# SyncE's queue in the chunk attention: the load of x one step sooner, ahead of the store

## Chip, cores and metric

The kernel runs on one core of a Trainium2 chip. The metric is the device time of one execution in microseconds (us), the median of several runs; lower is better. The five engines named below are TensorE (PE in the profile, with its weight loads as PEld), VectorE (DVE), ScalarE (ACT), GpSimd (POOL) and SyncE (SP), which here only issues DMAs.

## What is computed

The program is a network of two post-norm layers on 4096 tokens of width 256, all in float32: a long convolution, a mixture of experts, a chunk attention, and two layers of window attention with a gated feed-forward. The change lies in the third part, the chunk attention. Cut to what matters, with 16 heads of 16 numbers and chunks of 64 tokens:

```
qkv = (x @ W_qkv) -> q, k, v per head and chunk
attn = softmax(q k^T * scale + causal mask inside the chunk)
out_local = attn @ v
cum_k, cum_v = sums of the per-chunk means of k and v over all chunks before
cross = sigmoid(q . cum_k * scale)
out = out_local + cross * cum_v * 0.5
x = layernorm(x + out @ W_out)
```

## The kernel before

The tokens are cut into 32 tiles of 128 rows (two chunks each). A tile's x is 128 x 256 floats, 128 KB. `chunk_attention` (from line 967) keeps two buffers of everything that crosses tiles, named by the parity `u` of the tile. It is written as one instruction list for each engine, with counting semaphores between them: `wait(engine, count, t)` holds that engine's queue until the step named by `count` is done for tile `t`. `tile_pairs` runs tiles 0 and 1 written out, tiles 2 to 29 in a loop of two tiles a turn, and tiles 30 and 31 written out.

What the engines do in the body of tile `t`, in the order of their queues (line of the work in brackets):

- TensorE: transpose the output of tile t-2 (`turn_o`, L1372); project q and k of tile t+1 (`project`, L1353); project the output of t-2 (`project_out`, L1380); transpose x of tile t+2 (`turn_x`, L1345), for which it waits on `x_loaded[u]`; project v of t+1 (`project_v`, L1363); transpose the probabilities of t (L1419); scores of t+1 (`score`, L1393); values of t (L1431); gate arguments of t+1 (L1404).
- VectorE: mask, maximum and subtraction on the scores of t (L1271, L1275, L1277); spread k of t+1 (`spread_k`, `kx`, L1243); reciprocals and outputs of t-1 (L1285 to L1299); residual and statistics of t-2 (`statistics`, L1256 to L1263); sum of both parts of t-1 (L1306). `statistics` reads `ps_y`, which lies in one PSUM bank with the v projection, so it waits for `v_ps` of the next projection of v too: that is, for `project_v` of t+1, which stands behind `turn_x` of t+2 on TensorE.
- GpSimd: from the variance of t-2 to the scale and shift of its normalisation (`row_factor`, L1126 to L1130).
- ScalarE: copies out of PSUM (oT L1177, v L1169, q L1158, xT L1153, pT L1192), the exponentials (L1187, L1182), and last the normalised rows `y` of t-2 (L1199).
- SyncE: the load of x for t+2 (L1053), once `turn_x` of tile t has freed the buffer; `load_before`, two broadcast loads of earlier sums (L1080); `load_res`, x once more for the residual (L1057), once the residual of t-2 is done; and the store of `y` of t-2 (L1075), once ScalarE has made it.

SyncE's queue is in order, so what stands behind a wait in it waits too. The load of x(t+2) is the first thing in the body of tile t, so it stands right behind the store of y(t-3).

Of the kernel before, what the change touches and what calls it, by code (L numbers as in the profile page):

```python
# [17 lines left out]
TILES = TOKENS // P  # L18
# [24 lines left out]
def wait(engine, count, tile, k=None):  # L43
    engine.wait_ge(count.sem, count.at(tile, k))
# [27 lines left out]
def tile_pairs(engine, pairs, body):  # L72

    for u in (0, 1):
        body(u, u, 0, True)
    with engine.Fori(1, pairs - 1) as i:  # L80
        for u in (0, 1):
            body(i * 2 + u, u, i, True)
    for u in (0, 1):
        body(2 * (pairs - 1) + u, u, pairs - 1, u == 0)
# [882 lines left out]
def chunk_attention(nc, x_in, x_out, w_qkv_dram, w_out_dram, ident_dram, causal_dram, head_mask_dram, prefix_dram,  # L967
                    cum_v_dram, pair_dram, pads, prefetch=None):

    with ExitStack() as stack:  # L970
# [60 lines left out]
        xT_ps, xT_sb, qk_ps, qT_sb, v_ps, v_sb = c("xT_ps"), c("xT_sb"), c("qk_ps"), c("qT_sb"), c("v_ps"), c("v_sb")  # L1031
# [10 lines left out]
        def before(t, n):  # L1042
            return isinstance(t, int) and t < n

        def beyond(t):
            return isinstance(t, int) and t >= TILES

        with nc.Block() as block:

            @block.sync  # L1050
            def _(sp):
                def load(t, u):
                    sp.dma_start(x[u][:, :], x_in[bass.ds(t * P + 1, P), :]).then_inc(x_loaded[u], DMA)  # L1053

                def load_res(t, u):
                    wait(sp, res_done, t - 2)
                    sp.dma_start(x_res[u][:, :], x_in[bass.ds(t * P + 1, P), :]).then_inc(res_loaded[u], DMA)  # L1057

                for u in (0, 1):
                    sp.sem_inc(y_stored[u], DMA)  # L1060
                sp.dma_start(prefix[:, :], prefix_dram).then_inc(prefix_in, DMA)
                for u in (0, 1):
                    load(u, u)
                for dst, src in ((ident[:, :], ident_dram), (causal[:, :], causal_dram),
                                 (head_mask[:, :], head_mask_dram),
                                 (v_pairs[0][:, :, :, :], pair_dram), (v_pairs[1][:, :, :, :], pair_dram),
                                 (w_qkv[:, :, :], w_qkv_dram.rearrange("(k p) n -> p k n", p=P)),
                                 (w_out[:, :, :], w_out_dram.rearrange("(k p) n -> p k n", p=P))):
                    sp.dma_start(dst, src).then_inc(in_sem, DMA)
                if prefetch:  # L1070
                    prefetch(sp)

                def store(t, u):
                    wait(sp, y_done, t)
                    sp.dma_start(x_out[bass.ds(t * P + 1, P), :], y[u][:, :]).then_inc(y_stored[u], DMA)  # L1075

                def load_before(t, u):
                    wait(sp, crossed, t - 2)
                    for ch in range(CH):
                        sp.dma_start(before_v[u][ch * CHUNK:(ch + 1) * CHUNK, :],  # L1080
                                     cum_v_dram[bass.ds(t * CH + ch, 1), :].to_broadcast([CHUNK, DIM]))\
                            .then_inc(before_loaded[u], DMA)

                sp.wait_ge(cum_v_sb, 1)
                sp.dma_start(cum_v_dram, cum_v[:, :]).then_inc(cum_v_stored, DMA)
                sp.wait_ge(cum_v_stored, DMA)

                def tile(t, u, i, more):
                    if not beyond(t + 2):
                        wait(sp, xT_ps, t)  # L1090
                        load(t + 2, u)
                    load_before(t, u)
                    load_res(t, u)
                    if not before(t, 2):
                        store(t - 2, u)

                tile_pairs(sp, TILES // 2, tile)
                for u in (0, 1):
                    store(TILES - 2 + u, u)
                for u in (0, 1):  # L1100
                    sp.wait_ge(y_stored[u], DMA * (TILES // 2 + 1))
# [1648 lines left out]
```

## Time and profile before

| | us |
|---|---|
| median of 3 runs | 3081.97 |
| lowest and highest run | 3080.13, 3083.39 |
| the profiled execution, its own time | 3082.12 |
| its span, first to last instruction | 3080.3 |
| busy TensorE, of the span | 2657.3 (86%) |
| busy VectorE, of the span | 1576.1 (51%) |
| busy ScalarE, of the span | 1144.0 (37%) |

Busy shares are means over all stages of the network. The chunk attention is a short stage of it: SyncE issues its first load at 1164.25 us of the span and the window attention's first at 1459.52 us. In the rows further on, the times at the left are microseconds from the start of the span; what stands in square brackets at the end of a row of the timeline is how long the engine sat idle before it, and who released it.

### The profile page before, as it was taken

Reading aid. Unit: us, or ns where it says so; the run is one execution under the profiler, and the core shown is the slowest. Engines: PE = TensorE matmul, PEld = TensorE weight load, DVE = VectorE, ACT = ScalarE, POOL = GpSimd, SP = SyncE. Lnnn points to the kernel's source line nnn. Section 1 sums busy time; section 2 is a strip of 40 time slices with the busy share of each in tenths; the row PEclk is TensorE's granted clock in tenths of the full one; section 3 lists DMA queues with packets and bytes.
Section 4 is the critical chain, followed back from the end, with each engine's and each line's share of the span. In section 5 each row is a group of like instructions: output and inputs, shape, how many; then the busy total and the mean of one; then the engine's idle time right before and its main releaser. Section 6 shows DMA issues by size and latency. Waiting matters only on the chain. (4 is left out here: it accounts for less than half of the span.)

```text
span 3080.3 us, 61053 instructions
## 1 busy us (share of the span) xinstructions
PE 2657.3 (86%) x20086; PEld 1924.0 (62%) x20087; DVE 1576.1 (51%) x4355; ACT 1144.0 (37%) x2676; POOL 577.2 (19%) x551
## 2 busy tenths in 40 slices
PE   3877785899999947997899999789979999996998
PEld 1446675899999935776555555555645555553655
DVE  4765563211111155997677777533337777773343
ACT  1660031122222224554555556411125665552111
POOL 0000030122222200111222222111112222221221
PEclk9998995799999978999999999989989999998999
DMA  2007725355555553221211111111121111111211
GB/s 59 28 24 239 225 86 168 118 185 182 177 185 178 181 172 104 63 63 60 81 52 56 56 53 51 52 56 52 34 73 56 49 53 53 56 51 51 65 55 38
DMA packets 237812, 280.25 MB, mean 91 GB/s; under 512 B 21931, under 2 KB 211716, under 8 KB 237575
## 3 DMA queue, kind: packets, MB, share of 16 engines
q1 hardware_dynamic: 213884, 241.00, 24.6%
q10 hardware_dynamic: 16906, 18.88, 2.0%
q0 software_dynamic: 6912, 18.88, 1.9%
q8 instruction: 72, 1.18, 0.1%
q14 instruction: 38, 0.30, 0.0%
HBM read 238.03 MB, written 40.67 MB: 90 GB/s over the span
## 5 line engine op out<-in xcount | busy, mean ns | idle before, releaser
L272 POOL TENSOR_TENSOR win_inv_norm<-win_norm,win_minus_half 128x8 f32<-128x8 f32 x128 | 236.0, 1863 | 728.0 <-DVE win_norm L395 728.0
L310 ACT ACTIVATE win_probs<-win_masked,win_bias,win_inv_norm 128x256 f32<-128x256 f32 x512 | 303.2, 596 | 90.6 <-DVE win_bias L424 90.6
L2435 PEld LDWEIGHTS expert_ps_h<-expert_xT,first_high 128*128 128x128 f32 x2304 | 270.5, 193 | 5.6 <-issue 2.0
L2435 PE MATMUL expert_ps_h<-expert_xT,first_high 128*128 128x128 f32 x2304 | 271.1, 276 | 1.4 <-DVE expert_xT L2399 0.8
L2454 PE MATMUL expert_ps_y<-first_low,expert_hT 128*128 x1152 | 260.4, 379 | 0.0
L418 DVE CUSTOM_DVE_ANT_0 win_masked<-win_ps_s,win_mask 128x256 f32<-128x256 f32 x512 | 196.4, 421 | 119.8 <-issue 97.0
L495 PE MATMUL win_ps_qk<-last_w_qkv,win_hT 128*128 128x512 f32 x512 | 254.6, 621 | 1.1 <-issue 1.1
L2454 PEld LDWEIGHTS expert_ps_y<-first_low,expert_hT 128*128 128x128 f32 x1152 | 213.3, 190 | 26.1
L2387 ACT ACTIVATE expert_hT<-expert_ps_h 128x512 f32<-128x512 f32 x144 | 86.1, 598 | 283.4 <-PE expert_ps_h L2435 283.4
L950 PE MATMUL ffn_ps_y<-last_w_down,ffn_hidden 128*128 128x256 f32 x768 | 174.4, 381 | 5.5 <-DVE ffn_hidden L885 5.5
L940 PE MATMUL ffn_ps_a<-ffn_hT,last_w_up 128*128 128x512 f32 (+1 forms) x384 | 178.2, 593 | 0.0
L950 PEld LDWEIGHTS ffn_ps_y<-last_w_down,ffn_hidden 128*128 128x128 f32 x768 | 143.7, 190 | 36.6 <-DVE ffn_hidden L885 11.1
L885 DVE SCALAR_TENSOR_TENSOR ffn_hidden<-ffn_ps_a,ffn_bias_up,ffn_act_g 128x512 f32<-128x512 f32 x96 | 71.8, 748 | 182.2 <-ACT ffn_act_g L820 182.2
L2399 DVE COPY expert_xT<-expert_ps_x 128x256 f32<-128x256 f32 x72 | 30.6, 425 | 255.2 <-PE expert_ps_x L2424 255.2
L820 ACT ACTIVATE ffn_act_g<-ffn_ps_g,ffn_bias_up 128x512 f32<-128x512 f32 x80 | 55.0, 687 | 285.3 <-PE ffn_ps_a L940 285.3
L550 PE MATMUL win_ps_T<-win_ident,win_probs 128*128 128x128 f32 x1024 | 159.9, 279 | 0.0
L535 PE MATMUL win_ps_s<-win_kT,win_qT 64*128 64x256 f32 x1024 | 148.1, 408 | 11.4 <-DVE win_top L418 10.6
L940 PE MATMUL ffn_ps_g<-ffn_hT,last_w_up 128*128 128x512 f32 x320 | 154.1, 605 | 3.6 <-ACT ffn_hT L805 3.6
L317 ACT COPY win_pT<-win_ps_T 128x512 f32<-128x512 f32 x256 | 148.4, 580 | 21.7 <-PE win_ps_T L550 21.6
L550 PEld LDWEIGHTS win_ps_T<-win_ident,win_probs 128*128 128x128 f32 x1024 | 116.4, 141 | 59.3 <-issue 49.0
L495 PEld LDWEIGHTS win_ps_qk<-last_w_qkv,win_hT 128*128 128x128 f32 x512 | 89.9, 195 | 89.3 <-issue 89.3
L2410 DVE COPY expert_y<-expert_ps_y 128x256 f32<-128x256 f32 x72 | 30.6, 425 | 217.8 <-PE expert_ps_y L2454 217.8
(266 smaller groups left out, 4841.3 us busy)
## 6 DMA issues: line engine op xcount, KB each, us to landing
first_high<-expert_up SPq DMA_DIRECT2D x72, 1024.0 KB, 5.1
first_low<-taps_by_start SPq DMA_DIRECT2D x32, 576.0 KB, 5.4
first_low<-taps_by_start ACTq DMA_DIRECT2D x32, 576.0 KB, 4.9
win_inv_wide<-inv_rows SPq DMA_DIRECT2D x128, 128.0 KB, 2.9
first_low<-expert_down SPq DMA_DIRECT2D x8, 1024.0 KB
first_low<-out_rows SPq DMA_DIRECT2D x16, 512.0 KB, 8.8
win_rot<-rotary SPq DMA_DIRECT2D x64, 128.0 KB, 2.1
inner<-win_y SPq DMA_DIRECT2D x64, 128.0 KB, 1.7
```

What stands on the lines that cost most here:

```text
L272: pool.tensor_tensor(inv_norm[u][:, a, :], norm2[:, a, :], minus_half[:, :], ALU.pow)\
L310: act.activation(probs[:, p % 2, j, :], masked[:, p % 2, j, :], ACT.Exp, bias=bias[:, p, j:j + 1], scale=inv_norm[u][:, 0, h:h + 1], accum ...
L317: act.copy(pT[:, p, :, :], ps_T[:, p % 2, :, :]).then_inc(pT_sb.sem, 1)
L418: dve.tensor_tensor_reduce(out=masked[:, p % 2, j, :], in0=ps_s[:, j, p % 2, :], in1=mask[:, which, :, :].rearrange("p a k -> p (a k)"), s ...
L495: mm = pe.matmul(ps_qk[:, a, :], hT[u][:, k, :], w_qkv[:, k, a * INNER:(a + 1) * INNER], start=(k == 0), stop=(k == KT - 1))
L535: mm = pe.matmul(ps_s[:, j, p % 2, :], qT[half, p, :], kT[half, p, :, :].rearrange("d a k -> d (a k)"), start=True, stop=True)
L550: mm = pe.transpose(ps_T[:, p % 2, n, :], probs[:, p % 2, n // 2, (n % 2) * P:(n % 2 + 1) * P], ident[:, :])
L940: mm = pe.matmul(bank[0:m, f % 2, :], w_up[:, k, cols:cols + m], hT[:, k, :], start=(k == 0), stop=(k == KT - 1))
L950: mm = pe.matmul(ps_y[:, b, (n % 2) * DIM:(n % 2 + 1) * DIM], hidden[:, f, n * P:(n + 1) * P], w_down[:, f, :], start=(f == 0), stop=(f == ...
L2387: act.activation(hT[u][:, 4 * n:4 * n + 4, :], ps_h[:, u, n, :].rearrange("p (f t) -> p f t", f=4), ACT.Gelu)\
L2435: mm = pe.matmul(ps_h[:, u, n, f * P:(f + 1) * P], w_up[u][:, k, cols], xT[u][:, k, :], start=(k == 0), stop=(k == KT - 1))
L2454: mm = pe.matmul(ps_y[:, u, 0:DIM], hT[u][:, f, :], w_down[:, bass.ds((expert * FT + f) * DIM, DIM)], start=(f == 0), stop=(f == FT - 1))
```

## The change

In the body of tile t SyncE now issues `load_before(t)`, `load_res(t)`, then the load of x for t+3 into the other buffer (after `turn_x` of t+1), and then the store of y(t-2). The load of x(2) is taken out ahead of the first tile. Put on a line, the queue goes from "... store(t-3), x(t+2), before(t), res(t), store(t-2) ..." to "... x(t+2), store(t-3), before(t), res(t), x(t+3), store(t-2) ...". No DMA is added or dropped. The loop on SyncE's queue now covers tiles 2 to 27, and tiles 28 to 31 are written out; the other engines keep their loops.

```
-                def tile(t, u, i, more):
-                    if not beyond(t + 2):
-                        wait(sp, xT_ps, t)
-                        load(t + 2, u)
+                wait(sp, xT_ps, 0)
+                load(2, 0)
+
+                def tile(t, u):
                     load_before(t, u)
                     load_res(t, u)
+                    if not beyond(t + 3):
+                        wait(sp, xT_ps, t + 1)
+                        load(t + 3, 1 - u)
                     if not before(t, 2):
                         store(t - 2, u)
 
-                tile_pairs(sp, TILES // 2, tile)
+                for u in (0, 1):
+                    tile(u, u)
+                with sp.Fori(1, TILES // 2 - 2) as i:
+                    for u in (0, 1):
+                        tile(i * 2 + u, u)
+                for t in range(TILES - 4, TILES):
+                    tile(t, t % 2)
```

## Rows read from the trace of the kernel before

**Rows 1.** Busy time by engine in two stretches: the 27 tiles, and one tile after.

```profile
core 0: us, PE busy (x) PEld busy (x) DVE busy (x) ACT busy (x) POOL busy (x), PEclk, DMA share, GB/s
1208.32:1432.66 224.34, 205.77 (x2477) 168.67 (x2474) 203.23 (x433) 128.76 (x324) 35.04 (x109) 1.00 0.21 64
1432.66:1440.34 7.68, 7.68 (x112) 6.66 (x110) 7.41 (x17) 4.38 (x11) 1.02 (x5) 1.00 0.17 49
```

**Rows 2.** Waits from 1205 to 1432: us in total, times, longest; then SyncE's.

```profile
PE chunk_ps_T L1345 <- DMA chunk_x<-stage: 18.4, 27, 1.0
...
DVE chunk_res L1256 <- PE chunk_ps_vy L1363: 9.6, 14, 0.8
...
DVE chunk_scores L1271 <- PE chunk_ps_s L1393: 3.7, 13, 0.3
...
SPq L1075 <- ACT chunk_y L1199: 73.2, 27, 2.8
SPq L1057 <- DVE chunk_res L1256: 66.6, 28, 6.2
```

**Rows 3.** Timeline over one tile from the load of x: the ring of waits.

```profile
1301.73 0.36 SPq L1075 DMA_DIRECT2D stage<-chunk_y  x1
...
1302.78 0.34 SPq L1053 DMA_DIRECT2D chunk_x<-stage  x1
...
1304.78 0.44 PE L1345 MATMUL chunk_ps_T<-chunk_ident,chunk_x 128*128 128x128 f32 x2 [0.81 <-DMA chunk_x<-stage]
...
1305.05 1.03 PE L1363 MATMUL chunk_ps_vy<-chunk_w_qkv,chunk_xT 128*128 128x256 f32 x4
...
1306.44 0.42 DVE L1256 TENSOR_TENSOR chunk_res<-chunk_ps_vy,chunk_x_res 128x256 f32<-128x256 f32 x1 [0.63 <-PE chunk_ps_vy L1363]
...
1307.05 0.34 SPq L1057 DMA_DIRECT2D chunk_x_res<-stage  x1
...
1307.58 0.15 DVE L1263 TENSOR_SCALAR chunk_var_eps<-chunk_mean_var 128x1 f32<-128x1 f32 x1
...
1307.90 0.62 POOL L1126 TENSOR_TENSOR chunk_rstd<-chunk_var_eps,chunk_minus_half 128x1 f32<-128x1 f32 x1 [7.05 <-DVE chunk_var_eps L1263]
...
1308.86 0.19 POOL L1130 TENSOR_TENSOR chunk_shift<-chunk_mean_rstd,chunk_minus_one 128x1 f32<-128x1 f32 x1
...
1309.38 0.60 ACT L1199 ACTIVATE chunk_y<-chunk_res,chunk_shift,chunk_rstd 128x256 f32<-128x256 f32 x1
...
1310.14 1.08 ACT L1169 COPY chunk_v_pairs<-chunk_ps_vy 64x128 f32<-64x128 f32 x4
1310.17 0.36 SPq L1075 DMA_DIRECT2D stage<-chunk_y  x1
...
1310.80 0.34 SPq L1053 DMA_DIRECT2D chunk_x<-stage  x1
...
1311.32 1.10 PE L1380 MATMUL chunk_ps_vy<-chunk_w_out,chunk_oT 128*128 128x256 f32 x4
...
1312.85 0.44 PE L1345 MATMUL chunk_ps_T<-chunk_ident,chunk_x 128*128 128x128 f32 x2 [0.42 <-DMA chunk_x<-stage]
...
1314.24 0.42 DVE L1256 TENSOR_TENSOR chunk_res<-chunk_ps_vy,chunk_x_res 128x256 f32<-128x256 f32 x1
```

**Rows 4.** VectorE's first instruction of tiles 3, 30 and 31, from the timeline.

```profile
1208.32 1.22 DVE L1271 TENSOR_TENSOR chunk_scores<-chunk_ps_s,chunk_causal 128x1024 f32<-128x1024 f32 x1
...
1432.66 1.23 DVE L1271 TENSOR_TENSOR chunk_scores<-chunk_ps_s,chunk_causal 128x1024 f32<-128x1024 f32 x1 [0.20 <-PE chunk_ps_s L1393]
...
1440.34 1.22 DVE L1271 TENSOR_TENSOR chunk_scores<-chunk_ps_s,chunk_causal 128x1024 f32<-128x1024 f32 x1
```

**Rows 5.** VectorE at its loop's end: the branch's last step, the next scores.

```profile
L80 DVEq FUSED_REGOPS  x1: 63/63/63, 1299.3 to 1299.3; - x1
...
1299.71 1.23 DVE L1271 TENSOR_TENSOR chunk_scores<-chunk_ps_s,chunk_causal 128x1024 f32<-128x1024 f32 x1 [0.29 <-PE chunk_ps_s L1393]
```

**Rows 6.** Issue to landing of the loads of line 1053: min, median, max.

```profile
DMA to landing us min/median/max: 1.9/2.1/2.4
```

## The prediction

> **What bounds the kernel now.** The change touches one stage, so the whole-kernel shares say little, and I looked at the stage alone. I first read VectorE's first instruction of each tile in the timeline: tile 3 begins at 1208.32 and tile 30 at 1432.66 [rows 4], so 27 tiles take 224.34 us, 8.31 us each. They are the tiles that matter: the queue's order of x(2), x(3) and x(4) is the same before and after, and x(5) to x(31), the 27 loads that move, are wanted by TensorE in the bodies of tiles 3 to 29. Next, the busy time of that stretch: 205.77 us for TensorE and 203.23 for VectorE, 7.62 and 7.53 us a tile; ScalarE 128.76, 4.77 a tile; clock 1.00 throughout [rows 1]. Nobody is full, and two engines nearly are, so the cause must be a wait. The list of waits names it: TensorE stood 18.4 us in 27 waits for the data of x; VectorE stood 9.6 us for the v projection before its residual and 3.7 us for the scores [rows 2]. SyncE has time to spare: it waits 73.2 us for y and 66.6 us for the residual.
>
> The timeline shows why x is late: the load is a link of a ring [rows 3]. I followed one turn of it from the load at 1302.78 to the next at 1310.80. The data release TensorE after 2.00 us; the projection of v starts 0.27 later; the residual 1.39 after that (VectorE idle 0.63); the variance 1.14; GpSimd 0.32; shift 0.96; y 0.52; the store 0.79; and the next load stands 0.63 behind the store. The sum is 8.02 us. In the other parity store to load takes 1.05 (1301.73 to 1302.78), the turn of SyncE's loop lying between; that makes 8.44, and the mean of the two, 8.23, is near the 8.31 of a tile. So the store of an old tile, which waits for y, holds back the load of a new one, though the two share no data. That is the ring the change cuts.
>
> **The change part by part.** *What is issued.* The same DMAs; none is added. Two more tiles are written out on SyncE in place of one turn of its loop: nothing, since SyncE idles 2.7 us a tile for y (73.2 over 27) and 2.4 for the residual (66.6 over 28) [rows 2].
>
> *The load of x, moved up.* It now stands behind the residual's load. That one was issued at 1307.05; two issues in a row were 0.63 apart at 1310.17 and 1310.80, so x would go out at about 1307.7, by my estimate, 3.1 us sooner than 1310.80 [rows 3]. With the median landing of 2.1 [rows 6] it is there at 1309.8. TensorE was ready for it at 1312.43 (1312.85 less its wait of 0.42), 2.6 us later; with a tile half a us shorter some 2.1 us remain. The whole 18.4 us of x waits should therefore go. The added wait, for the transposition of x(t+1), holds nothing: that was done one body earlier, before the residual for which the queue has just waited.
>
> *The store, moved behind that load.* The queue then idles for y anyway, and the issue of x takes 0.6 of the 2.7 us. If the load did hold the store, ScalarE wants that buffer of y only two tiles later. The two broadcast loads go out 0.6 sooner, no longer behind x, and the turn of SyncE's loop (0.42 in the ring above) now falls ahead of them, where nobody waits.
>
> *What becomes of the 18.4 us.* They can't all come back, as VectorE is late next. Lower bound for the case that the ring is cut: only its 9.6 us for the v projection go, the wait that stands behind x. Upper bound: tile 30 is a tile without any load of x, and it took VectorE 7.68 us [rows 1, 4]; 27 such are 207.4 us, 17.0 less than now. TensorE's own busy time would allow 18.6 (224.34 less 205.77), so it binds a little later than VectorE. Between 9.6 and 17.0 I take the named waits of VectorE together, 9.6 + 3.7 = 13.3 us: 211.0 us, 7.82 a tile. It is 0.14 above tile 30's 7.68, as it should be: tile 30 is written out, while each of the 13 turns of VectorE's loop has a branch at its end. The last step of it starts at 1299.3 and the scores at 1299.71 with 0.29 idle [rows 5]; 0.14 over 27 tiles is 3.8 us, or 0.29 a turn.
>
> TensorE's busy rows need a caution: in tile 30 it shows 7.68 of 7.68 busy, more than the mean 7.62 of the tiles before, although it transposes no x there [rows 1]. So part of that busy time is stretched by waiting. The Trainium skill (Trainium Kernel Development and Optimization, "Performance Expectations") says the same: matmul busy time is a bad measure because matmuls are pipelined, and that of weight loads a good one. By the weight loads (168.67 over 27) TensorE would need but 6.25 us a tile, and VectorE's bound of 17.0 would stay the nearer one; by the busy row the two are within 0.2 us of each other.
>
> *Sum.* The stages follow one another, so the gain counts in full: the profiled execution's 3082.12 less 13.3 is 3068.8. That execution lies 0.15 over the median of the runs, 3081.97; the forecast for the median is 3068.7 us.
>
> **The rivals.** *A second ring takes over.* The projection of the output waits for ScalarE's copy of v, which stands behind y on ScalarE. From the variance at 1307.58 over shift, y and v to the projection at 1311.32 is 3.74; to the transposition, ready at 1312.43, 1.11; then 0.27, 1.39 and 1.14 as above: 7.65 us a tile [rows 3]. That is only 0.17 under the 7.82 of the forecast, and y and the copy stand in ScalarE's queue behind other work. Against it: TensorE idled nowhere in the stretch for ScalarE, only for x [rows 2], and with x early the leg to the residual has no longer to wait for it. If its legs grew by 0.45 us in all, a tile would take 8.1 and the gain be 27 x 0.21 = 5.7 us: 3076.3.
>
> *The wait only moves.* If x were not what VectorE's wait hangs on, the time would stay at 3082. For it speaks only that VectorE sits idle in one parity of tiles alone (14 waits of 27); against it, that the ring's legs add up to the tile's length.
>
> *Slower: x behind the residual.* The new order closes a ring of its own: residual of one tile, 0.61 to its neighbour's load, 0.63 to the load of x, 2.1 landing, 0.27, 1.39: 5.0 us to the next residual, against 7.8 to be had. It decides once the landing takes 4.9 us, and costs time against today from 5.4 on; at 5.7 a tile would take 8.6 and the kernel 3090. Two loads of 128 KB then come 0.6 us apart. The Trainium skill (DMA: Bandwidth & Descriptors, "Queues, rings and completion order") has each DMA engine take descriptors in the order of its ring, which speaks for x waiting behind the residual. But in the old order x followed a store of the same size by the same 0.63, and the slowest of 32 landings took 2.4 [rows 6].
>
> *More than forecast.* Both VectorE and TensorE close up to TensorE's 18.4: 3063.7.
>
> **How the numbers follow.** Cut ring with VectorE as the bound, gains of 8.5 to 17: 0.81. Second ring, gains of 3 to 8.5 us: 0.08. No change: 0.05. Slower: 0.03. More than 17: 0.03. A measurement of this kernel can tell about 0.2% (6.2 us) from no change. Faster takes 0.81, 0.03 and 0.04 of the second ring, 0.88; the same 0.04 and 0.05, 0.09; slower 0.03. Range: from the lower bound of a tile, 17.0 off (3065), down to 3064.5 for a run's scatter, up to 8.5 off (3073.5), under the 9.6 of VectorE's first wait by the same scatter. Outside lie 0.03 below and 0.16 above.
>
> **What the profile would show.** Right: no idle time of TensorE before line 1345 in tiles 3 to 29; x issued about 0.6 us after the residual's load, landing still near 2.1; VectorE's wait for the v projection gone and its tiles 7.7 to 7.9 us apart; a remnant before the scores at each turn of the loop; store issues following y as closely as now. Wrong: TensorE idle before line 1380 or 1372 (second ring), VectorE's 9.6 us still there, or landings of x beyond 4 us. Wrong most easily is the size: VectorE and TensorE are so close that each may hold the other for tenths of a us, and each 0.1 us a tile is 2.7 us in all.

## The result, and the profile after

| | us |
|---|---|
| before, median of the 6 runs beside it | 3081.98 (3079.81 to 3088.62) |
| after, median of 6 runs | 3060.40 (3058.90 to 3061.43) |
| after over before | 0.9927, 95% interval 0.9914 to 0.9940 |
| profiled execution after: its time, its span | 3058.90, 3057.1 |

The change makes the kernel 21.6 us faster. The direction was forecast; the size was not: 3060.4 lies under the low end of the range, 3064.5. Timed again beside other runs of before, the changed kernel gave 3064.95 against 3082.40, ratio 0.9947 (0.9931 to 0.9963), 17.5 us. That median lies inside the range, by 0.45 us. So the whole time scatters by some us, and the 27 tiles of the chunk attention that the prediction is about are the better measure. They are read as before [rows 4], from VectorE's first instruction of tile 3 to that of tile 30. The first view after is the busy time by engine in that stretch, and in what follows up to the next stage:

```profile
core 0: us, PE busy (x) PEld busy (x) DVE busy (x) ACT busy (x) POOL busy (x), PEclk, DMA share, GB/s
1204.43:1410.14 205.71, 204.16 (x2487) 170.07 (x2486) 198.96 (x434) 127.26 (x324) 34.82 (x109) 1.00 0.23 69
1410.14:1438.50 28.36, 18.74 (x181) 14.24 (x178) 17.42 (x47) 11.09 (x26) 5.09 (x16) 0.77 0.15 48
```

The 27 tiles take 205.71 us instead of 224.34 [rows 1], 18.6 us less: 7.62 us a tile for 8.31. A second trace of each kernel gives 205.74 and 224.59, 18.9 less. Both are more than the 17.0 at the upper end of the forecast.

In SyncE's timeline of two tiles the load of x (L1053) now follows the residual's load (L1057) by 0.62 us and stands ahead of the store (L1075):

```profile
1302.45 0.35 SPq L1057 DMA_DIRECT2D chunk_x_res<-stage  x1
1303.07 0.33 SPq L1053 DMA_DIRECT2D chunk_x<-stage  x1
1305.27 0.36 SPq L1075 DMA_DIRECT2D stage<-chunk_y  x1
1306.39 1.21 SPq L1080 DMA_DIRECT2D chunk_before_v<-cum_v  x2
1310.17 0.34 SPq L1057 DMA_DIRECT2D chunk_x_res<-stage  x1
1310.80 0.33 SPq L1053 DMA_DIRECT2D chunk_x<-stage  x1
1313.09 0.36 SPq L1075 DMA_DIRECT2D stage<-chunk_y  x1
```

All the waits of [rows 2] for x and for the v projection are gone from the list of 1205 to 1432. Two of the rows that are left and SyncE's two are these. VectorE's wait for a projection falls into the last tiles, behind the 27, as does its only other one in the list:

```profile
ACT chunk_probs L1196 <- DVE chunk_scores L1286: 12.6, 29, 0.9
...
DVE chunk_res L1265 <- PE chunk_ps_vy L1389: 1.4, 1, 1.4
...
SPq L1057 <- DVE chunk_res L1265: 74.2, 29, 3.2
SPq L1075 <- ACT chunk_y L1208: 54.6, 30, 2.5
```

ScalarE now waits for VectorE's scores; in the 27 tiles the list has no wait of VectorE. TensorE's transposition of x and VectorE's rows around it carry no idle time in brackets, against 0.42 to 0.81 and 0.63 in [rows 3]:

```profile
1303.09 0.42 DVE L1315 TENSOR_TENSOR chunk_o<-chunk_o_local,chunk_o_cross 128x256 f32<-128x256 f32 x1
...
1303.58 1.22 DVE L1280 TENSOR_TENSOR chunk_scores<-chunk_ps_s,chunk_causal 128x1024 f32<-128x1024 f32 x1
...
1306.09 1.23 DVE L1286 TENSOR_TENSOR chunk_scores<-chunk_scores,chunk_top 128x1024 f32<-128x1024 f32 x1
...
1307.24 1.28 DVE L1252 TENSOR_TENSOR chunk_kx<-chunk_ps_f,chunk_head_mask 128x512 f32<-128x512 f32 x2
...
1307.35 0.38 PE L1354 MATMUL chunk_ps_T<-chunk_ident,chunk_x 128*128 128x128 f32 x2
...
1309.19 0.41 DVE L1308 TENSOR_TENSOR chunk_o_cross<-chunk_before_v,chunk_cross 128x256 f32<-128x256 f32 x1
...
1309.57 0.42 DVE L1265 TENSOR_TENSOR chunk_res<-chunk_ps_vy,chunk_x_res 128x256 f32<-128x256 f32 x1
...
1310.82 0.42 DVE L1315 TENSOR_TENSOR chunk_o<-chunk_o_local,chunk_o_cross 128x256 f32<-128x256 f32 x1
...
1311.16 1.22 DVE L1280 TENSOR_TENSOR chunk_scores<-chunk_ps_s,chunk_causal 128x1024 f32<-128x1024 f32 x1
...
1318.33 0.43 DVE L1315 TENSOR_TENSOR chunk_o<-chunk_o_local,chunk_o_cross 128x256 f32<-128x256 f32 x1
...
1318.83 1.23 DVE L1280 TENSOR_TENSOR chunk_scores<-chunk_ps_s,chunk_causal 128x1024 f32<-128x1024 f32 x1
```

Here is the size that the prediction missed. A tile is 7.58 us (1303.58 to 1311.16) or, where VectorE's loop turns, 7.67 (1311.16 to 1318.83): both under the 7.82 of the forecast, and the first under the 7.68 that was taken for the floor.

### The profile page after: what moved, and what is told of

It reads as the page before. It is cut to its first block and busy times, and to the rows that moved or that the text cites. A ratio compares the mean times of both kernels' runs of the same rounds, so it can differ in the third digit from the quotient of the medians.

```text
span 3057.1 us, 61041 instructions
## 1 busy us (share of the span) xinstructions
PE 2660.9 (87%) x20086; PEld 1929.7 (63%) x20087; DVE 1571.4 (51%) x4355; ACT 1142.5 (37%) x2676; POOL 577.4 (19%) x551
```

## The experiments

All kernels but act_store and before_again start from the changed one. The 27 tiles are read from each trace as above. The medians were taken beside four sets of runs of before, so they are compared by their ratios.

| kernel | 27 tiles, us | a tile | median | over before (95%) |
|---|---|---|---|---|
| before, first and second trace | 224.34, 224.59 | 8.31, 8.32 | | |
| after_again | 205.74 | 7.62 | 3064.95 | 0.9947 (0.9931 to 0.9963) |
| old_order | 218.78 | 8.10 | 3076.84 | 0.9983 (0.9975 to 0.9992) |
| act_store | 205.72 | 7.62 | 3064.92 | 0.9945 (0.9930 to 0.9960) |
| half_turns | 209.30 | 7.75 | 3068.57 | 0.9944 (0.9931 to 0.9957) |
| dve_more | 216.71 | 8.03 | 3076.36 | 0.9979 (0.9969 to 0.9989) |
| pe_more | 205.93 | 7.63 | 3063.88 | 0.9936 (0.9923 to 0.9949) |
| dve_less | 204.27 | 7.57 | 3062.84 | 0.9931 (0.9918 to 0.9944) |
| x_before_res | 205.76 | 7.62 | 3060.70 | 0.9928 (0.9909 to 0.9947) |
| dve_written_out | 202.99 | 7.52 | 3061.53 | 0.9935 (0.9917 to 0.9954) |
| cross_on_pool | 200.08 | 7.41 | 3061.80 | 0.9936 (0.9917 to 0.9956) |
| both | 199.99 | 7.41 | 3056.80 | 0.9921 (0.9907 to 0.9935) |

**Is it this stage, or the whole program?** Two more traces, with no edit.

> The changed kernel once more, for a second trace. In its first trace the 27 tiles between VectorE's first instruction of tile 3 and that of tile 30 took 205.71 us (224.34 before), 18.6 us less, while the stretch ahead of the chunk attention was 5.0 us shorter and the one behind it 2.2 us shorter; the medians differ by 21.6 us. Theory A (the ring through the store was cut, the rest is scatter of other stages from one execution to the next): the 27 tiles again 205.5 to 206 us, the stretches around them off by some us either way. Theory B (the new program is also faster outside this stage): the stretch ahead of the stage again about 5 us shorter than in the first trace of before, and the median again some 21 us under before.

> The kernel before once more, for a second trace. Theory A (scatter): the start of the chunk attention moves by some us against its 1164.3 in the first trace; the 27 tiles stay at 224 to 225 us. Theory B (something outside the stage is faster in the changed program): the stage starts at 1164 again, within 1 us.

The stretch ahead of the chunk attention ended at 1166.1 us in the second trace of after and at 1165.8 in that of before, against 1159.2 and 1164.3 in the first ones: the 5 us of the first pair are scatter, as theory A says. What follows the last tiles scatters too: 26.86 and 28.40 us before, 28.36 and 26.32 after, the longer ones at a lower granted clock of TensorE. The rows are those of before's two traces and of after_again:

```profile
1432.66:1459.52 26.86, 16.46 (x188) 13.13 (x186) 17.53 (x46) 11.15 (x26) 4.81 (x16) 0.86 0.15 47
```
```profile
1434.70:1463.10 28.40, 18.72 (x188) 14.44 (x186) 17.51 (x46) 11.15 (x26) 4.80 (x16) 0.72 0.15 46
```
```profile
1416.48:1442.80 26.32, 16.35 (x182) 12.38 (x178) 17.43 (x47) 11.09 (x26) 5.08 (x16) 0.84 0.16 51
```

**Is it the order?** old_order puts the store back in front.

```
                     load_before(t, u)
                     load_res(t, u)
+                    if not before(t, 2):
+                        store(t - 2, u)
                     if not beyond(t + 3):
                         wait(sp, xT_ps, t + 1)
                         load(t + 3, 1 - u)
-                    if not before(t, 2):
-                        store(t - 2, u)
```

> The changed program's text, with loads of x still named as t+3 and tiles 28 to 31 written out, but the store of y(t-2) put ahead of the load of x(t+3): the order of the DMAs is that of the kernel before, only the loop's bounds and place are new. Theory A (the order on the queue does it): back to 3079 to 3084 us, 27 tiles of 8.2 to 8.35 us, TensorE waiting about 18 us for x. Theory B (a part of the gain is the new text of the program, wherever it acts): 3 to 6 us less than before, 3076 to 3079, with TensorE's waits for x unchanged.

The DMAs have before's order again, and yet 5.6 of the 18.6 us stay. Theory B had the size right, but no cause, and it had TensorE's waits for x unchanged, which they are not. SyncE's timeline shows the cause: store and load are now 0.63 apart in every tile (before: 1.05 in every second one [rows 3]), and the turn of the loop lies after the load, ahead of the broadcast loads, 1.09 us behind it:

```profile
1301.30 0.36 SPq L1075 DMA_DIRECT2D stage<-chunk_y  x1
1301.93 0.33 SPq L1053 DMA_DIRECT2D chunk_x<-stage  x1
1303.02 1.21 SPq L1080 DMA_DIRECT2D chunk_before_v<-cum_v  x2
...
1309.37 0.36 SPq L1075 DMA_DIRECT2D stage<-chunk_y  x1
1310.01 0.34 SPq L1053 DMA_DIRECT2D chunk_x<-stage  x1
```

The 0.42 that the turn put into the ring every second tile is 0.21 a tile; measured, 8.31 less 8.10 is 0.21, or 5.6 us in 27 tiles. By the list of waits TensorE still waits for x in all of them, now 12.9 us in 27 waits instead of 18.4 [rows 2]:

```profile
PE chunk_ps_T L1354 <- DMA chunk_x<-stage: 12.9, 27, 0.6
```

So the change has two parts: the turn of the loop leaves the ring (5.6 us), and the wait for y leaves it (the other 13.1). This split holds for steps taken in this order; the next kernel shows that the turn costs nothing once the wait for y is gone.

**Is it the wait for y in front?** act_store is the kernel before with the store taken off SyncE. ScalarE issues it a tile later; ScalarE's loop starts two tiles later for it, with tiles 0 to 3 written out. The cut:

```
-                    if not before(t, 2):      # SyncE
-                        store(t - 2, u)
...
+                    if not before(t, 3):      # ScalarE, after turned_x(t + 2, u)
+                        store(t - 3, 1 - u)
```

> The kernel before, its SyncE queue in the old order without the store; ScalarE issues the store of y(t-3) in the body of tile t, behind its copy of xT. The load of x is not moved in the text, but there is no wait for y ahead of it any more. Theory A (what held x back was the wait for y in front of it): TensorE's waits for x gone and 3059 to 3065 us, with up to 0.4 us a tile of ScalarE's time for the issue, which idles 0.9 us there. Rival (the load has to be issued a whole body sooner, or the residual's load must precede it): TensorE still waits for x, 3075 to 3082.

205.72 us, the same as after to 0.01 us, without moving a load in the text: what held x back was the wait in front of it. The turn of SyncE's loop still lies right ahead of the load of x here (residual's load to x is 1.05 us across it, 1303.39 to 1304.44, against 0.60 without), and costs nothing. The issue took 0.34 us in ScalarE's queue and did not lengthen the tiles.

**Every tile, or every second?** half_turns keeps the new order for even t and puts the store first for odd t.

```
+                    if u == 1 and not before(t, 2):
+                        store(t - 2, u)
                     if not beyond(t + 3):
                         wait(sp, xT_ps, t + 1)
                         load(t + 3, 1 - u)
-                    if not before(t, 2):
+                    if u == 0 and not before(t, 2):
                         store(t - 2, u)
```

> The changed kernel with the new order in the bodies of even tiles alone; in odd bodies the store of y stays ahead of the load of x(t+3), which is then the load of an even tile and stands behind the turn of the loop no longer. Theory A (each load of x behind a wait for y costs its own tile): the waits for x fall in one parity only, and the gain is between a third and two thirds of the whole, 3067 to 3074. Rival (VectorE or another engine evens it out, because a ring needs a late load in every tile): nearly the whole gain, 3060 to 3064.

Of 18.6 us 15.0 stay, 81%: between the two expectations, though the median, 3068.57, lies in the range of theory A. TensorE waits in 13 tiles only, 6.3 us. In its trace two tiles take 15.52 us (1305.81 to 1321.33), against 15.25 after and 16.21 for old_order (2 x 8.103), so one late load in a pair costs 0.27 and two cost 0.96. A load that waits for y every tile closes the ring; one in every second tile is mostly caught up in the next, which is argued from these sums. From the list of waits and VectorE's timeline:

```profile
PE chunk_ps_T L1356 <- DMA chunk_x<-stage: 6.3, 13, 0.6
```
```profile
1305.81 1.22 DVE L1282 TENSOR_TENSOR chunk_scores<-chunk_ps_s,chunk_causal 128x1024 f32<-128x1024 f32 x1
1313.64 1.23 DVE L1282 TENSOR_TENSOR chunk_scores<-chunk_ps_s,chunk_causal 128x1024 f32<-128x1024 f32 x1
1321.33 1.23 DVE L1282 TENSOR_TENSOR chunk_scores<-chunk_ps_s,chunk_causal 128x1024 f32<-128x1024 f32 x1
```

**Does anything hang on x now?** x_before_res puts the load of x ahead of the residual's load as well.

```
                     load_before(t, u)
-                    load_res(t, u)
                     if not beyond(t + 3):
                         wait(sp, xT_ps, t + 1)
                         load(t + 3, 1 - u)
+                    load_res(t, u)
```

> The changed kernel with the load of x(t+3) put ahead of the residual's load too, so that it waits for no result of the tile at all but the freed buffer. Theory A (x comes in time already; nothing hangs on it): 27 tiles of 7.62 us as in the changed kernel, 205.5 to 206 us in all, and the time of the changed kernel within its scatter, 3058 to 3066. Rival (the new ring, residual to residual through both loads, holds some of the tiles): 7.5 us a tile or less, 3 us or more gained.

205.76 us: nothing hangs on it, and the ring through the residual's load, the rival on the slower side, holds no tile.

**What sets the pace after?** dve_more adds a memset of an unused buffer to VectorE's tile; pe_more runs each transposition of x twice:

```
                     if not before(t, 1):
                         both_parts(t - 1)
+                    dve.memset(extra[:, :], 0.0)
...
-                    for k in range(KT):
+                    for k in 2 * list(range(KT)):
                         mm = pe.transpose(ps_T[:, 1, KT + k, :], ...)
```

> The changed kernel with one more instruction on VectorE at the end of each tile's body, a memset of 128 x 512 in an unused buffer (its price is read from its own row). Theory A (VectorE sets the pace after the change): each tile grows by the price of the memset, so 28 to 32 times that price in all; with 0.3 us a tile that is some 9 us. Rival (TensorE sets the pace, its busy time being 204.2 of 205.7 us): less than a third of the price comes through.

> The changed kernel with each transposition of x done twice on TensorE (two more matmuls of 128 x 128 a tile, about 0.27 us in a row). Theory A (VectorE sets the pace, TensorE's busy time is stretched by waiting): under 0.1 us a tile comes through, 0 to 3 us in all. Rival (TensorE sets the pace): 0.2 to 0.3 us a tile, 6 to 9 us in all.

The memset's row in dve_more, one memset and what follows it in the timeline, and the busy time by engine over the 27 tiles of pe_more:

```profile
L1334 DVE MEMSET chunk_extra<- x24: 485/485/485, 1216.4 to 1401.1; 128x512 f32 x24
```
```profile
1304.74 0.48 DVE L1334 MEMSET chunk_extra<- 128x512 f32 x1
1305.14 1.16 DVE L1281 TENSOR_TENSOR chunk_scores<-chunk_ps_s,chunk_causal 128x1024 f32<-128x1024 f32 x1
```
```profile
1207.50:1413.43 205.93, 205.92 (x2538) 176.81 (x2534) 199.16 (x433) 125.73 (x324) 34.84 (x109) 1.00 0.23 69
```

The memset is 0.485 us long, and the next instruction starts some 0.08 before its end, so from start to start it takes 0.40. The tile grows by 0.41 on average, the whole price: 0.47 in even tiles and 0.33 in odd ones, at whose end the loop turns. The two matmuls add 0.01 us a tile, though TensorE's busy row is already full. VectorE sets the pace, and the two matmuls (0.22 us, below) find room in slack of TensorE that the busy row does not show.

**The terms of VectorE's tile.** Three kernels take work off it: dve_less (the epsilon's addition to GpSimd), dve_written_out (32 tiles in place of the loop) and cross_on_pool (the product for `o_cross` to GpSimd). The edits are cut to what moves:

```
+                    pool.tensor_tensor(var_eps[:, :], mean_var[:, 1:2], eps[:, :], ALU.add)...      # dve_less
-                    dve.tensor_scalar(var_eps[:, :], mean_var[:, 1:2], EPS, None, ALU.add)...
...
-                tile_pairs(dve, TILES // 2, tile)                                                    # dve_written_out
+                for t in range(TILES):
+                    tile(t, t % 2, t // 2, t < TILES - 1)
...
-                    dve.tensor_tensor(heads(o_cross[:, :]), heads(before_v[u][:, :]), wide(cross[:, :]), ALU.mult)   # cross_on_pool
+                    pool.tensor_tensor(heads(o_cross[:, :]), heads(before_v[u][:, :]), wide(cross[:, :]), ALU.mult)
```

> The changed kernel with the addition of the epsilon to the variance (0.15 us, with its wait about 0.2 us a tile) moved from VectorE to GpSimd. Theory A (VectorE sets the pace): 0.1 to 0.2 us a tile less, 3 to 6 us in all, so 3055 to 3058. Rival 1 (TensorE is as full, so nothing more can come): within 1 us of the changed kernel. Rival 2 (the second ring over GpSimd, ScalarE's y and the output's projection is already tight): slower, as GpSimd's part of it grows by 0.2 to 0.3 us: up to 6 us more.

> The changed kernel with VectorE's 32 tiles written out in place of its loop, so that VectorE has no branch; all else as changed. In the changed kernel's trace tiles that end with the loop's branch are 7.67 us long, the others 7.58. Theory A (VectorE sets the pace and the branch costs 0.09 us a turn): all tiles 7.58, 27 tiles 204.5 us, 1.2 us less; in the time of the kernel that is lost in the scatter. Rival (the long tiles are long for another engine's branch): 205.7 as before.

> The changed kernel with the product of cross and cum_v (o_cross, 0.41 us, 0.33 from start to start) moved from VectorE to GpSimd, which idles most of a tile. Theory A (VectorE sets the pace, and the next bound is at least 0.3 us below): about 7.29 us a tile, 9 us less than the changed kernel: 3051 to 3056. Rival 1 (another ring or TensorE stands right under VectorE, as the small gain of 0.05 us a tile suggests when the addition of epsilon was moved off VectorE): 7.5 to 7.6 us a tile, 1 to 3 us less. Rival 2 (GpSimd's product is so slow that it holds back the sum of both parts): slower than the changed kernel.

dve_less gave 0.05 us a tile of the 0.1 to 0.2 expected. The addition takes GpSimd 0.32 us where it took VectorE 0.15. By the list of waits, in every second tile TensorE now idles ahead of the output's projection, ScalarE's y waits for the shift, and VectorE waits for the scores. These are the signs of the prediction's second ring. That it lies close under VectorE, as rival 2 had it, is argued from them; it did not make the kernel slower:

```profile
PE chunk_ps_vy L1391 <- issue: 3.0, 13, 0.3
ACT chunk_y L1212 <- POOL chunk_shift L1143: 2.8, 13, 0.3
DVE chunk_scores L1282 <- PE chunk_ps_s L1404: 2.2, 13, 0.2
```

dve_written_out gave 0.10 a tile, 2.7 us, more than the 1.2 that was expected from 7.67 less 7.58: its tiles are 7.52, so the even tiles got shorter too. The timelines show where. Across the turn, the sum of both parts and the next scores start 0.50 apart after (1318.33 to 1318.83), 0.34 without a turn and 0.34 written out; and in even tiles the product for `o_cross` and the residual start 0.38 apart (1309.19 to 1309.57), against 0.33 in odd tiles and written out. So the loop costs VectorE 0.16 at the turn and 0.05 in the other tile. In the loop it also works out the values for its waits in registers, 64 times 40 ns in the stretch from 1210 to 1405; written out, these instructions are not there. That they, with the branch, make up the two gaps is argued. The row is that of after:

```profile
L44 DVEq ALU_OP  x64: 40/40/45, 1212.0 to 1400.9; - x64
```

cross_on_pool gave 0.21 of the 0.33 us a tile that the product takes VectorE from start to start. GpSimd's product takes 0.62 us, hidden. Something else then holds the tile at 7.41, and the last kernel, with both edits, says that it is not VectorE:

> The changed kernel with both lighter VectorE edits: the product of cross and cum_v on GpSimd, and VectorE's tiles written out. Alone they gave 7.41 and 7.52 us a tile against 7.62. Theory A (VectorE still sets the pace): the two add up, 7.3 us a tile, 8 us less than the changed kernel in the 27 tiles, and the lowest time of all, 3051 to 3057. Rival (with 7.41 another bound, TensorE or the ring over ScalarE, is reached): 7.38 to 7.42 a tile, nothing on top of the product's move.

```profile
1210.97:1410.96 199.99, 199.99 (x2489) 170.98 (x2486) 191.95 (x407) 125.47 (x324) 51.52 (x136) 1.00 0.23 71
```
```profile
ACT chunk_qT L1180 <- PE chunk_ps_f L1370: 6.8, 27, 0.3
```

The first row is the busy time over its 27 tiles, the second from its list of waits. The rival was right: 7.41 again. ScalarE's copy of q waits for TensorE's projection in all 27 tiles, and VectorE's spread of k waits for that copy. TensorE has no idle time left, and pe_more fits: a pair of transpositions takes 0.22 (1307.35 to the v projection at 1307.57 in the trace of after), and 7.41 and 0.22 make 7.63. That 7.41 is TensorE's own floor is argued from these, not shown by taking work off it. In time, both is the fastest kernel of the study, 3056.8 us, 24.2 under its runs of before; its interval overlaps that of the changed kernel, and only its tiles, 5.7 us shorter in all, tell the two apart.

## Why the prediction was wrong in size

**Right.** The ring was read rightly: store, load, landing, transposition, v projection, residual, y. act_store and old_order show it, the second with 8.10 us a tile where the legs without the loop's turn added up to 8.02. The waits for x went altogether; x lands 2.2 us after its issue and is early; the slowest took 3.4, under the 4.9 at which the residual's load would have held it. VectorE is next, as said. The stage's gain reaches the end of the kernel. From the instructions of line 1053 after:

```profile
DMA to landing us min/median/max: 2.0/2.2/3.4
```

**The step that failed** is the size given to VectorE's waits and floor: "Between 9.6 and 17.0 I take the named waits of VectorE together, 9.6 + 3.7 = 13.3 us", 7.82 us a tile. It is 7.62, or 5.3 us less in 27 tiles. The named waits were too small a sum. From start to start in VectorE's timeline, over the 27 tiles of before and of after:

| VectorE's step | before, us | after, us | given back | in the list of waits |
|---|---|---|---|---|
| product for `o_cross` to residual (v projection) | 21.72 | 9.50 | 12.2 | 9.6 |
| sum of both parts to next scores (scores) | 14.46 | 11.24 | 3.2 | 3.7 |
| subtraction to spread of k (copy of q) | 33.57 | 30.86 | 2.7 | none |

Together they give back 18.1 of the 18.6 us; the second traces agree to 0.3 us in each row. The third wait, for ScalarE's copy of q and through it for TensorE, is too short in each tile to show as idle time.

The prediction checked its 7.82 against tile 30, and that it came out "as it should be" was chance. Both terms of that check were too large:

- Tile 30's 7.68 was taken for a tile in which VectorE waits for nothing. It has no load of x, but it still had the wait for q. The timeline of before shows its spread of k (L1243) 1.29 us after the start of the subtraction (L1277), and right behind ScalarE's copy of q (L1158), which had waited for TensorE:

```profile
1435.17 1.23 DVE L1277 TENSOR_TENSOR chunk_scores<-chunk_scores,chunk_top 128x1024 f32<-128x1024 f32 x1
...
1436.05 0.37 ACT L1158 COPY chunk_qT<-chunk_ps_f 128x256 f32<-128x256 f32 x1 [0.23 <-PE chunk_ps_f L1353]
...
1436.46 1.29 DVE L1243 TENSOR_TENSOR chunk_kx<-chunk_ps_f,chunk_head_mask 128x512 f32<-128x512 f32 x2
```

  After the change these two are 1.15 apart (1306.09 to 1307.24), in tile 30 too: with TensorE ahead the copy of q is there in time. Tile 30, written out both times, then takes 7.51:

```profile
1410.14 1.22 DVE L1280 TENSOR_TENSOR chunk_scores<-chunk_ps_s,chunk_causal 128x1024 f32<-128x1024 f32 x1
...
1417.65 1.22 DVE L1280 TENSOR_TENSOR chunk_scores<-chunk_ps_s,chunk_causal 128x1024 f32<-128x1024 f32 x1
```

  With all tiles written out (dve_written_out) 27 of them take 202.99 us, where the prediction had 207.4: 4.4 us.
- VectorE's loop was given 0.14 us a tile, 3.8 us in all, from the idle time ahead of the scores [rows 5]. The profile puts that idle time down to TensorE's scores, and in part it was that wait, as the second row of the table shows. The loop costs 2.7 us (205.71 less 202.99).

So neither end of the range was a bound. The upper one, 17.0, came from a tile that stood behind a wait too short to look like one. The gain of the tiles, 18.6, has the size of the "more than forecast" that was given 0.03, but not its mechanism: the tiles did not close up to TensorE, which still had slack (pe_more), and that its busy time "would allow 18.6" is chance, since cross_on_pool and both run at 7.41. The remaining 3.0 us of the measured 21.6 are put down to scatter outside the stage: the second pair of medians differs by 17.5.

**Half right.** The turn of SyncE's loop was seen in the ring and said to fall "where nobody waits", but no price was set on that; taken alone, in old_order, it is worth 5.6 us. The second ring, put at 7.65 us, is not the bound at 7.62: from the variance to the transposition of x its legs took 4.85 us before and 4.38 after (1302.97 to 1307.35). The caution on TensorE's busy time held: pe_more shows TensorE busy for 205.92 of 205.93 us, and yet two more matmuls a tile cost nothing. The Trainium skill (Trainium Kernel Development and Optimization, "Performance Expectations") names MFU (the share of the peak arithmetic reached) and the busy share of weight loads as the good measures of how close a kernel is to roofline. Taken as a floor, as the prediction took it, the weight loads' busy time reads 6.33 us a tile here (170.98 over 27) where both runs at 7.41 and TensorE shows no idle time, so in this stage it is too low by 1.1 if 7.41 is TensorE's floor.

## What to carry to other kernels

In a queue that issues in order, look at what a load stands behind: a store that waits for the end of one tile makes the start of the next depend on it, and the turn of the queue's loop, if it falls between them, is paid in the same ring. Add up the legs of the ring from the timeline; if they make the length of a tile, the place of the wait is the fault, and the two ways around it that were tried here, an earlier place for the load and another queue for the store, gave the same to 0.01 us. The gain is then set by the next bound, and that is not the sum of the named waits, since the list of idle times left one of them out here and showed another too small: find a tile without any of them, and check each start-to-start step between its instructions, before it is taken for a floor.

## What was not expected of the hardware

- VectorE's busy time in the 27 tiles fell from 203.23 to 198.96 us with the same work (433 and 434 rows). An instruction that neither waits nor reads what the one ahead has just written starts some 0.08 us before the end of the one ahead (1306.09 and 1.23 us long, the next at 1307.24); one that had to wait does not (1435.17 and 1.23 long, the next at 1436.46). Overlapped time is counted as busy once. So idle times in brackets tell less than a wait costs, and here a wait of 0.14 us has no bracket at all.
- The stretch of the long convolution, which no edit touches, took from 177.9 us (after) to 186.1 (x_before_res) between its first load and the next stage's, and 183.7 in the second trace of after. So two traces of one kernel differ by 5.8 us in this stretch alone, nearly a third of the 18.6 that the change brings:

```profile
227.16 159.07 SPq L1873 DMA_DIRECT2D first_low<-taps_by_start  x32
405.01 0.34 SPq L1979 DMA_DIRECT2D out_ident<-ident  x1
```
```profile
230.21 165.35 SPq L1873 DMA_DIRECT2D first_low<-taps_by_start  x32
416.31 0.34 SPq L1979 DMA_DIRECT2D out_ident<-ident  x1
```
